# GpSimd's order in a batch of the first attention: the reciprocal root before the leftover weight piece

### What does this kernel compute?

```python
def _layernorm(x, axis=-1, eps=1e-05):
    m = jnp.mean(x, axis=axis, keepdims=True)
    v = jnp.var(x, axis=axis, keepdims=True)
    return (x - m) / jnp.sqrt(v + eps)
...
x = x + _L0_attn_a_ref(_layernorm(x, axis=-1), ...)   # 16 heads of 8, causal, relative bias
x = x + _L0_ffn_ref(_layernorm(x, axis=-1), ...)      # 8 experts, 2 per token, and a shared one
x = x + _L0_attn_b_ref(_layernorm(x, axis=-1), ...)
x = x + _L0_ffn_ref(_layernorm(x, axis=-1), ...)
```

### Which lines change?

In GpSimd's step of batches 1 to 5 the split of the leftover piece moves from the start of the step to behind the reciprocal root of the layer norm and ahead of the remainders of q. In batch 6, which has no layer norm of a later batch, it stays at the start of the step. Only the order of these instructions on GpSimd changes.

```diff
             def step(b, like, base):
-                if whole is not None and 1 <= like < NB - 1:
+                if whole is not None and like == NB - 2:
                     split_weights(b * SPLITS - 1)
...
                         nc.gpsimd.memset(qs[0][:].bitcast(F32), 0.0).then_inc(s["q_set"], 1)
+                    if whole is not None and 1 <= like:
+                        split_weights(b * SPLITS - 1)
                     if like <= -1:
                         gather_rows(like + 3, 0, 1)
```

### What did one profiled run look like?

One profiled execution on the slowest core, in us unless ns is written; L12 is line 12 of the kernel. 1 busy time (PEld: TensorE's weight loads), 2 busy tenths in 40 slices (PEclk: granted clock), 3 DMA queues, 4 the chain that ended last, 5 costly groups with the idle time before them and its releaser, 6 DMA issues. The chain is left out here.

```text
span 1697.8 us, 29362 instructions
## 1 busy us (share of the span) xinstructions
PE 1241.4 (73%) x8698; PEld 840.4 (50%) x8806; DVE 1096.1 (65%) x3541; ACT 829.3 (49%) x1646; POOL 564.8 (33%) x658
## 2 busy tenths in 40 slices
PE   1549778877999484799823579888899643899970
PEld 0226445545565473688611235444455442788760
DVE  4647656656771667576537688877876356676772
ACT  1126445544556274676611256655666403676750
POOL 4101211211100542776146451110110254776076
PEclk9869889989999597899965789999999855999985
DMA  4713223223210201588714231212220112788322
GB/s 107 115 40 95 66 67 106 65 80 94 79 54 3 62 13 50 149 243 221 178 53 99 61 84 47 55 37 50 59 60 5 44 32 66 195 258 217 127 68 76
DMA packets 104819, 152.02 MB, mean 90 GB/s; under 512 B 24790, under 2 KB 78614, under 8 KB 101398
## 3 DMA queue, kind: packets, MB, share of 16 engines
q1 hardware_dynamic: 94684, 129.76, 27.7%
q0 software_dynamic: 9984, 20.47, 6.6%
HBM read 108.38 MB, written 41.80 MB: 88 GB/s over the span
## 5 line engine op out<-in xcount | busy, mean ns | idle before, releaser
L785 DVE CUSTOM_DVE_ANT_0 a_row_ps<-a_row_ps,a_rowbias 128x512 f32<-128x512 f32 (+3 forms) x512 | 234.9, 521 | 84.5 <-remote 46.4
L785 DVE CUSTOM_DVE_ANT_0 m_row_ps<-m_row_ps,m_rowmask 128x512 f32<-128x512 f32 (+3 forms) x512 | 234.6, 522 | 60.0 <-PE m_row_ps L562 36.5
L679 ACT ACTIVATE a_prob<-a_col_ps 128x512 f32<-128x512 f32 (+1 forms) x384 | 177.6, 527 | 89.3 <-PE a_col_ps L581 89.1
L679 ACT ACTIVATE m_prob<-m_col_ps 128x512 f32<-128x512 f32 (+1 forms) x384 | 174.3, 533 | 70.4 <-PE m_col_ps L581 70.1
L562 PE MATMUL a_row_ps<-a_ks,a_qs 128*128 128x384 bf16 (+3 forms) x488 | 107.9, 324 | 91.2 <-DVE a_rowmax L785 68.7
L562 PE MATMUL m_row_ps<-m_ks,m_qs 128*128 128x384 bf16 (+3 forms) x496 | 119.4, 323 | 69.7 <-DVE m_rowmax L785 43.6
L1545 DVE TENSOR_TENSOR f_hl<-f_hid,f_hh 128x512 fp32r<-128x512 f32 x124 | 88.0, 732 | 71.7 <-ACT f_hh L1358 70.1
L576 PE MATMUL a_col_ps<-a_qs,a_ks 128*128 128x256 bf16 (+3 forms) x475 | 119.5, 296 | 20.1 <-DMA a_qs<-maxima 20.0
L581 PE MATMUL a_col_ps<-a_keyhigh,identb 128*128 128x240 bf16 (+1 forms) x512 | 123.1, 255 | 8.4 <-issue 5.8
L576 PE MATMUL m_col_ps<-m_qs,m_ks 128*128 128x384 bf16 (+3 forms) x481 | 110.8, 305 | 19.3 <-DMA m_qs<-maxima 17.4
L562 PEld LDWEIGHTS a_row_ps<-a_ks,a_qs 128*128 128x128 bf16 x512 | 47.2, 101 | 144.8 <-DVE a_rowmax L785 105.8
(11 more groups left out here) (381 smaller groups left out, 3162.3 us busy)
## 6 DMA issues: line engine op xcount, KB each, us to landing
f_w<-w_halves SPq DMA_DIRECT2D x46, 512.0 KB, 5.2
g_w<-w_halves SPq DMA_DIRECT2D x46, 512.0 KB, 5.0
w_halves<-a_pair SPq DMA_DIRECT2D x18, 512.0 KB, 3.9
qk_parts<-a_qkp SPq DMA_DIRECT2D x48, 128.0 KB, 2.3
qk_parts<-m_qkp SPq DMA_DIRECT2D x48, 128.0 KB, 2.3
y_rows<-f_yrow SPq DMA_DIRECT2D x23, 256.0 KB, 4.9
y_rows<-g_yrow SPq DMA_DIRECT2D x23, 256.0 KB, 5.0
a_pair<-in_whole SPq DMA_DIRECT2D x18, 256.0 KB, 2.6
```

The costliest lines, as they stand in the source:

```text
L679: nc.scalar.activation(prob[PBUF[h]][:, SEQ * i:SEQ * i + width], col_ps[i][:, 0:width], ACT.Exp).then_inc(s["exp_done"], 1)
L785: ins = nc.vector.tensor_tensor_reduce(row_ps[i][:, col:col + width], row_ps[i][:, col:col + width], bias, 1.0, MASK, ALU.add, ALU.max, ro ...
```

### How long did it take before?

| what | before |
|---|---|
| time, median of 3 runs (lowest to highest) | 1703.04 us (1701.33 to 1708.47) |
| the profiled execution's own time | 1699.57 us |
| its span | 1697.8 us |
| TensorE matmul busy | 1241.4 us (73%) |
| VectorE busy | 1096.1 us (65%) |
| ScalarE busy | 829.3 us (49%) |
| GpSimd busy | 564.8 us (33%) |
| mean granted TensorE clock | 0.87 |

### Faster or slower?

The edit saved 3.2% of the run time.

| what | before | after |
|---|---|---|
| time, median (lowest to highest) | 1704.87 us (1701.33 to 1708.47) | 1648.35 us (1645.3 to 1657.81) |
| ratio of the two, 95% interval | | 0.9678 [0.9632, 0.9723] |
| span of the profiled execution | 1697.8 us | 1645.6 us |
| VectorE's wait for the root, whole first attention | 49.8 us, 7 times | 3.3 us, 2 times |
| mean granted TensorE clock | 0.87 | 0.88 |

(A fourth run of the kernel before was made with those of the kernel after, so its median is 1704.87 here.) The change made the kernel 56.5 us faster, 47 to 63 us by the interval. The forecast was 1661 us with a range from 1650 to 1678, so the gain was larger than forecast and the median lies just under the range.

A forecast was written before the change was run, and what follows sets the result against it. VectorE, TensorE and ScalarE, taking turns in batches 1 to 5 of the first attention, stood behind GpSimd's late weight piece. Five waits, 45 us, less 3 us for new transfer waits: 1703 - 42 = 1661 us, range 1650 to 1678.

The forecast's parts named there:

- That the late weight piece held up the whole batch: First attention, batches 1 to 5: GpSimd's wait for a late piece delays the variance step; VectorE idles 10.26 us.
- That nothing would wait for the moved split: On SyncE, behind the store of the maxima: first command needing the split near 241 us, split ending near 239, 2 us slack.
- The size of the waits: First attention: four waits cost 36.2 us, 9.05 each; with the fifth batch at the same price, 45 us.
- The deduction of 3 us for new waits on transfers: Taken off the 45 us gain, because transfers then lie closer together: 3 us.
- That a denser TensorE might be granted less clock: First attention's batches: clock 0.67 instead of 0.89, 4.7 us more per batch, kernel about 1727 us; chance of slower 0.02.

### Why was the prediction right in its main step and wrong in its sum?

**That the late weight piece held up the whole batch: right, and the main cause.** In batches 1 to 5 of the first attention GpSimd stood at the split of a piece whose load had not landed, the reciprocal root waited behind it by program order, and VectorE, TensorE and ScalarE behind the root. VectorE's waits for the root fell from 49.8 us to 3.3 us with the change, and the way from the aggregation of mean and variance to the normalization from 57.9 us to 10.9 us over the five batches: 47.0 us of the 54.5 us by which the profiled execution reached the feed-forward earlier. With the old order kept and only the late piece loaded early into a buffer of its own, the kernel took 1650.92 us, a ratio of 0.9666 [0.9633, 0.9698], the same as the change's 0.9678 [0.9632, 0.9723]. So it is the wait that was worth the time, not the order by itself.

**That nothing would wait for the moved split: right.** It was forecast to end 2 us before SyncE's store of the maxima, behind which SyncE first needs it. In batch 2 of the first attention it ended at 228.42 us, 0.3 us after that store had been issued, so this slack was not there. But SyncE reloads the maxima first, and the split piece's own store followed at 230.09 us, 0.56 us behind the reload; in the kernel before the gap was 0.57 us. In the five batches the split ended 1.3 to 6.9 us before its store was issued.

**The size of the waits: 2 us short.** Four waits of 9.05 us on average were taken for five, 45 us. The fifth was 10.31 us, and the ways from the aggregation to the normalization, which hold the waits, became 47.0 us shorter.

**The deduction of 3 us for new waits on transfers: wrong, and the step that failed.** In place of minus 3 us the sum should have had plus 6 us there, for which the forecast had no term. No new wait of that kind shows: from batch 1's aggregation to the feed-forward TensorE waited 0.7 us for transfers in the kernel before and 0.2 us after. What the wait had cost was more than its length: with TensorE idle for 10 us the granted clock fell to 0.50 (1.2 of 2.4 GHz) and stayed there until some four microseconds after the matmuls had begun again, and the 32 value matmuls in that stretch took 3.61 us, against 2.36 us at full clock. From the normalization to their end a batch took 7.0 to 7.3 us in the kernel before and 5.6 to 5.9 us in the kernel after, 6.8 us less over the five batches. Outside the waits the five batches became 6.1 us shorter. With matmuls of no use put into the wait to keep TensorE busy, and the wait left in, the clock stayed at 1.00 in two batches of three, and this way took 5.93 and 5.56 us, the same as with the change. In those two batches the half clock is shown to be the cause; in the other three the trace alone speaks for it. Of the Trainium skill, the page "TensorE: Matmul & The Clock Gate", Part 1, says that the array's clock is halved once the array has been idle for a while and is released by sustained activity; the trace agrees (1.00 to 0.50 in the wait, back to 1.00 after the matmuls had run for four microseconds).

The corrected sum, 47 + 6 = 53 us, would have given 1650 us. The medians differ by 56.5 us, with an interval from 47 to 63 us, so the last 3 us are within what the runs can tell.

**That a denser TensorE might be granted less clock: it went the other way.** In batches 1 to 4 the granted clock rose from between 0.89 and 0.94 to between 0.97 and 1.00 when a batch's 48 to 50 us of matmuls were packed into 50 to 55 us.

**What stays open.** The profiled execution after had 2.3 us less of a lead at the first gather of the feed-forward's rows than at its first normalization (122.0 us between them, against 119.7 us before). With the old order and matmuls of no use in the waits it was 122.0 us there too, so this isn't put down to the change; its cause wasn't looked for.

### What carries over to other kernels?

An engine with slack can still set the pace: ask of each of its waits what stands behind it in program order, and whom that holds up. Where a wait for a late transfer stands ahead of something short that others need, either move the short thing ahead or make the transfer early; here both were worth the same. When such a wait leaves TensorE idle for several microseconds, count the half clock behind it too, here 1.1 to 1.5 us each time. A shorter wait is no safe sign of a smaller price: with the order changed in two batches alone, a wait of 3.64 us was followed by value matmuls of 4.50 us, the longest of all.

### What did the runs show of the hardware that was not expected?

The clock falls late and comes back late. In batch 2 of the kernel before it still stood at 1.00 for about 4 us after TensorE had stopped, so the wait itself hides the fall, and all of the price is paid afterwards, by the first matmuls. It also fell in the shortest of the waits (5.44 us in batch 3), about 2 us after TensorE had stopped: 0.77 in the stretch from 301 to 302 us and 0.50 in the next, in which the normalization started (302.39 us). With the order changed in batches 2 and 4 alone, batch 3 waited only 3.64 us. There the clock fell only when the normalization had started (0.97 from 292 to 293 us, then 0.50) and came back between 299 and 300 us; the way from the normalization to the end of the value matmuls took 7.87 us, against 5.57 us with the whole change. So the shortest wait was followed by the highest price, 2.3 us. And activity inside a wait doesn't always help: 9.23 us of filler matmuls kept the clock up in two batches, but in the batch where 2.8 us of idle time and four row matmuls followed, it fell to 0.50 while the value matmuls ran, and they took 3.78 us.
